# Per-sample adapters as a fifth contraction chunk instead of merging them into the weights, in front of a routed FFN

## What was changed

Nothing is merged. The base weights are split once, in setup (`base_hi`, `base_lo`), and so are B (`b_hi`, `b_lo`) and A, which TensorE turns first. For each pair of tiles TensorE makes the 128 inner products A x as 128 x 256 in `ps_lora` (12 matmuls of 256 columns); ScalarE copies them, times cond, to `lora_hi`, VectorE makes `lora_lo` from the same PSUM, and each tile's product gets a fifth chunk, `lora` times B. A tile thus takes 5 x 6 matmuls of 264 columns where it took 4 x 6; a batch takes 2 x 12 matmuls of 256 columns for the adapters where it took 4 x 6 of 264. `x` is split four tiles deep (it was two), and GpSimd loses `weigh`, `wb_low` and its share of `merged_low`.

```diff
-        x_hi = [sb(one, f"x_hi{i}", [P, KC, P], F32R) for i in range(2)]
+        x_hi = [sb(one, f"x_hi{j}", [P, 2, KC, P], F32R) for j in range(2)]
...
 # GpSimd, in a batch
-                    if t == TB - 1 and not last:
-
-                        weigh(pool, b + 2)
-                    if not (last and t == TB - 1):
-                        x_low(n + 1, t + 1)
-                    if t == TB - 1 and not last:
-                        merged_low(pool, b + 1, 2)
-                        wb_low(pool, b + 2)
+                    if not (last and t):
+                        x_low(n + TB - 1, t + TB - 1)
...
 # ScalarE
+            def lora_high(q, j, b):
+                wait(act, lora_done, q + 1)
+                wait(act, linear_done, 2 * q - 2)
+                act.activation(lora_hi[j][:].rearrange("p i t -> p (i t)"), ps_lora[:, 0:2 * P], ACT.Copy,
+                               scale=cond_sb[:, bass.ds(b, 1)]).then_inc(lora_hi_done, 1)
...
-                    if t == TB - 1 and not last:
-                        for k in range(KC):
-                            merged_high(b + 1, k)
-                        wb_high(b + 2)
+                    if t == 1:
+                        lora_high(2 * b + 1, 1, b)
+                    if t == 3 and not last:
+                        lora_high(2 * b + 2, 0, b + 1)
...
 # VectorE
-            def merge(b, k):
-                wait(vec, lora_done, b * KC + k + 1)
-                if not isinstance(b, int) or b:
-                    wait_merged_low(vec, b - 1, k)
-                vec.tensor_tensor(halves(merged[:, k, :]), ps_wb[:, :, 0:HALF], halves(base_sb[:, k, :]), ALU.add)\
-                    .then_inc(merged_done, 1)
+            def lora_low(q, j, b):
+                wait(vec, lora_hi_done, q + 1)
+                vec.scalar_tensor_tensor(lora_lo[j][:].rearrange("p i t -> p (i t)"), ps_lora[:, 0:2 * P],
+                                         cond_sb[:, bass.ds(b, 1)],
+                                         lora_hi[j][:].rearrange("p i t -> p (i t)").bitcast(F32),
+                                         ALU.mult, ALU.subtract).then_inc(lora_lo_done, 1)
...
-                    merge(b + 1, 0)
...
-                    merge(b + 1, 1)
+                lora_low(2 * b + 1, 1, b)
...
-                    merge(b + 1, 2)
...
-                    merge(b + 1, 3)
...
-                    merged_low(vec, b + 1, 0)
-                    merged_low(vec, b + 1, 1)
-                    merged_low(vec, b + 1, 3)
+                    lora_low(2 * b + 2, 0, b + 1)
                     linear_out(b * TB + 3, 3)
...
 # TensorE
+            def adapters(q, j):
+                wait(pe, x_lo_done, 2 * q + 2)
+                wait(pe, lora_lo_done, q)
+                for k in range(KC):
+                    last = split_product(ps_lora[:, 0:2 * P].rearrange("p (i t) -> p i t", i=2),
+                                         (a_hi[:, k, :], a_lo[:, k, :]),
+                                         (x_hi[j][:, :, k, :], x_lo[j][:, :, k, :]), k == 0, k == KC - 1)
+                last.then_inc(lora_done, 1)
+
+            def linear(n, b, t, first):
+                j, i = t // 2, t % 2
                 wait(pe, x_lo_done, n + 1)
                 wait(pe, xc_done, n - 1)
                 for k in range(KC):
+                    if first:
+                        pe.wait_ge(base_lo_done, k + 1)
+                    wide_product(ps_xc[i], (x_hi[j][:, i, k, :], x_lo[j][:, i, k, :]),
+                                 (base_hi[:, k, :], base_lo[:, k, :]), k == 0, False)
+                if first:
+                    pe.wait_ge(b_lo_done, 1)
+                if i == 0:
+                    wait(pe, lora_lo_done, 2 * b + j + 1)
+                wide_product(ps_xc[i], (lora_hi[j][:, i, :], lora_lo[j][:, i, :]), (b_hi, b_lo), False, True)\
+                    .then_inc(linear_done, 1)
...
-                    linear(n, b, t, last)
-                    if t < 2 and not last:
-                        adapters(b + 1, t)
+                    linear(n, b, t, t == 0 and not before and isinstance(n, int) and n == 0)
+                    if t == 0:
+                        adapters(2 * b + 1, 1)
                     if t == 2 and before == 2:
                         make_lists(b - 2)
                     if t == 2 and not last:
-                        adapters(b + 1, 3)
+                        adapters(2 * b + 2, 0)
```

More of the change, by code:

```diff
@@ L66, in adaln_moe @@
         setup = ExitStack()
-        SETUP = KC * D + 2 * KC * P + D + 2 * P + KC + 4 + KC * E2 + 64
+        SETUP = KC * D + KC * WIDE + 2 * KC * P + 2 * D + WIDE + 2 * P + KC + 4 + KC * E2 + 64
         sb(setup, "w_hi_before_setup", [P, WCOLS - SETUP], F32)
         base_nat = sb(setup, "base_nat", [P, KC, D], F32)
+        base_sb = sb(setup, "base_sb", [P, KC, WIDE], F32)
+        a_raw = sb(setup, "a_raw", [P, D], F32)
+        b_sb = sb(setup, "b_sb", [P, WIDE], F32)
         b_nat = sb(setup, "b_nat", [P, KC, P], F32)
@@ L96, in adaln_moe @@
         x_in = [sb(one, f"x_in{i}", [P, KC, P], F32) for i in range(2)]
-        x_hi = [sb(one, f"x_hi{i}", [P, KC, P], F32R) for i in range(2)]
[L98 to L113, removed]
+        x_hi = [sb(one, f"x_hi{j}", [P, 2, KC, P], F32R) for j in range(2)]
+        x_lo = [sb(one, f"x_lo{j}", [P, 2, KC, P], F32R) for j in range(2)]
+        base_hi = sb(one, "base_hi", [P, KC, WIDE], F32R)
+        base_lo = sb(one, "base_lo", [P, KC, WIDE], F32R)
+        a_hi = sb(one, "a_hi", [P, KC, P], F32R)
+        a_lo = sb(one, "a_lo", [P, KC, P], F32R)
+        b_hi = sb(one, "b_hi", [P, WIDE], F32R)
+        b_lo = sb(one, "b_lo", [P, WIDE], F32R)
+        lora_hi = [sb(one, f"lora_hi{j}", [P, 2, P], F32R) for j in range(2)]
+        lora_lo = [sb(one, f"lora_lo{j}", [P, 2, P], F32R) for j in range(2)]
         xc = [sb(one, f"xc{i}", [P, WIDE], F32) for i in range(2)]
@@ L142, in adaln_moe @@
         ps_xc = [ps(one, f"ps_xc{i}", [P, 2, D]) for i in range(2)]
-        ps_wb = ps(one, "ps_wb", [P, 2, D])
+        ps_lora = ps(one, "ps_lora", [P, D])
         ps_rank = ps(one, "ps_rank", [P, TB + 1, E])
@@ L169, in adaln_moe @@
         lora_in = sem("lora_in")
+        cond_in = sem("cond_in")
         small_in = sem("small_in")
@@ L181, in adaln_moe @@
         setup_step = sem("setup_step")
-        a_split = sem("a_split")
+        a_turned = sem("a_turned")
+        a_hi_done = sem("a_hi_done")
+        a_lo_done = sem("a_lo_done")
+        b_hi_done = sem("b_hi_done")
+        b_lo_done = sem("b_lo_done")
+        base_hi_done = sem("base_hi_done")
+        base_lo_done = sem("base_lo_done")
         c_sum = sem("c_sum")
@@ L188, in adaln_moe @@
         x_lo_done = sem("x_lo_done")
-        wb_done = sem("wb_done")
-        wb_hi_done = sem("wb_hi_done")
-        wb_lo_done = sem("wb_lo_done")
         lora_done = sem("lora_done")
[L193 to L197, removed]
+        lora_hi_done = sem("lora_hi_done")
+        lora_lo_done = sem("lora_lo_done")
         linear_done = sem("linear_done")
@@ L240, in adaln_moe @@
         y_scaled = sem("y_scaled")
-        LORA = 2 * 16
         SMALL = 3 * 16
@@ L256, in over_batches @@
             batch(B - 1, 2, True)
[L258 to L281, removed]
         def router_base_at(c):
@@ L328, in _ @@
             load(ident[:], consts[:, IDENT:IDENT + P], router_in)
+            load(cond_sb[:, 0:B], cond, cond_in)
+            load(a_raw[:], lora_a, a_in)
             load(b_nat[:], lora_bT.rearrange(chunks, k=KC), nat_in)
-            load(b_sb[:, 0:D], lora_b, lora_in)
-            load(cond_sb[:, 0:B], cond, lora_in)
-            load(a_raw[:], lora_a, a_in)
             load(base_nat[:], base_w.rearrange(chunks, k=KC), base_nat_in)
             load(bias_col[:], base_bT, base_nat_in)
+            load(x_in[0][:], x_tile(0), x_loaded[0])
             load(base_sb[:, :, 0:D], base_wT.rearrange(chunks, k=KC), base_in)
-            load(x_in[0][:], x_tile(0), x_loaded[0])
+            load(x_in[1][:], x_tile(1), x_loaded[1])
+            load(b_sb[:, 0:D], lora_b, lora_in)
             load(bias[:, 0:D], base_b.partition_broadcast(P), bias_in)
-            load(x_in[1][:], x_tile(1), x_loaded[1])
             load_weights(0, 0)
@@ L344, in _ @@
             sp.sem_inc(gates_stored, 16)
-            sp.wait_ge(x_lo_done, 1)
-            load(x_in[0][:], x_tile(2), x_loaded[0])
+            for n in range(2, TB):
+                sp.wait_ge(x_lo_done, n - 1)
+                load(x_in[n % 2][:], x_tile(n), x_loaded[n % 2])
             def batch(b, before, last):
@@ L350, in batch @@
                     n = b * TB + t
-                    if not (last and t >= TB - 3):
-                        wait(sp, x_lo_done, n + 2)
-                        load(x_in[(t + 3) % 2][:], x_tile(n + 3), x_loaded[(t + 3) % 2])
+                    if not last:
+                        wait(sp, x_lo_done, n + 3)
```

(117 more changed lines are left out.)

## What the kernel has to compute

```python
SCALING = 2.0
out  = einsum('btc,oc->bto', x, W_base) + b_base
h    = einsum('btc,erc->bter', x, As)                 # 8 adapters x rank 16 = 128 inner products
xc   = out + einsum('bter,eor,be->bto', h, Bs, cond) * SCALING

x_norm, c_norm = xc / max(|xc|, eps), centroids / max(|centroids|, eps)
logits = x_norm @ c_norm.T + xc @ w_route.T           # 8 experts
gates  = softmax over the two highest logits of a token
h      = gelu(einsum('bsd,edh->bseh', xc, w1) + b1)   # 256 hidden units an expert
y      = x + einsum('bse,bsed->bsd', gates, einsum('bseh,ehd->bsed', h, w2) + b2)
```

## Where the time went without the edit

| | us |
|---|---|
| median of 3 runs (509.37 to 511.42) | 511.27 |
| the profiled execution | 509.28 |
| its span | 507.5 |

### Profiler output for the unedited kernel

How to read it: one execution, slowest core, us unless ns; L and a number is a source line. 1 busy time by engine, 2 the same in 40 slices (tenths; PEclk the granted TensorE clock), 3 DMA queues, 4 the chain that set the end, 5 groups by cost and what they waited for, 6 DMA issues and landing times.

```text
span 507.5 us, 10527 instructions
## 1 busy us (share of the span) xinstructions
PE 410.4 (81%) x2900; PEld 373.9 (74%) x2900; DVE 338.8 (67%) x756; ACT 260.8 (51%) x611; POOL 343.7 (68%) x289
## 2 busy tenths in 40 slices
PE   3998696979786776168989889998988899899960
PEld 3997595969786675168868778887878798788850
DVE  3378889899999999745555555565545466456640
ACT  2247645455556544135555556565645566555550
POOL 0169869688897975644766776767766767767672
PEclk9999979799898977559999999999998999999995
DMA  7366665556556662144887986897877888778784
GB/s 267 106 193 205 203 209 169 167 165 215 145 201 181 208 207 91 23 127 118 177 160 152 152 141 131 163 152 130 158 132 125 153 144 148 143 148 160 117 159 61
DMA packets 36690, 78.71 MB, mean 155 GB/s; under 512 B 9248, under 2 KB 9632, under 8 KB 36016
## 3 DMA queue, kind: packets, MB, share of 16 engines
q0 software_dynamic: 16512, 39.64, 42.6%
q1 hardware_dynamic: 20144, 38.67, 24.6%
HBM read 50.90 MB, written 35.78 MB: 171 GB/s over the span
## 4 chain that ended last, share of the span: by engine, by line
DMA 32%; PE 20%; DVE 19%; issue 16%; ACT 4%; POOL 4%; POOLq 1%; SPq 1%; DVEq 1%; ACTq 0%
DMA out<-y_out,scatter_ix 15%; DMA rows<-xc_rows,gather_ix 14%; PE ps_xc L1038 7%; DVE merged_lo L273 5%; PE ps_wb L1038 3%; PE ps_rows L1149 2%; ACT y_out L659 2%; DVE xc L721 2%; DVE row_hot L805 1%; DVE merged L712 1%; POOL out L482 1%; DMA x_in<-in_xT 1%; DMA bias_col<-in_base_bT 1%; POOL rows L474 1%; DVE logits L740 1%
## 5 line engine op out<-in xcount | busy, mean ns | idle before, releaser
L482 POOL DMA_INDIRECT out<-y_out,scatter_ix x70 | 112.1, 1602 | 53.5 <-issue 25.8
L474 POOL DMA_INDIRECT rows<-xc_rows,gather_ix x76 | 77.9, 1024 | 33.2 <-issue 19.0
L1030 PE MATMUL ps_hid<-g_hi,w_hi 128*128 128x256 f32 x288 | 81.8, 284 | 2.2 <-DVE g_lo L979 2.2
L1031 PE MATMUL ps_hid<-g_lo,w_hi 128*128 128x256 f32 x288 | 81.5, 283 | 0.0
L1032 PE MATMUL ps_hid<-g_hi,w_lo 128*128 128x256 f32 x288 | 81.5, 283 | 0.0
L1038 PE MATMUL ps_xc<-merged_hi,x_hi 128*128 128x264 f32 x256 | 60.3, 321 | 25.2 <-DVE merged_lo L273 24.8
L973 DVE COPY gate_table<-rows 128x8 f32 (+1 forms) x74 | 13.9, 188 | 84.2 <-DMA rows<-xc_rows,gather_ix 80.1
L1149 PE MATMUL ps_rows<-ident,rows 128*128 128x128 f32 x296 | 45.7, 291 | 26.3 <-DMA rows<-xc_rows,gather_ix 26.0
L1038 PEld LDWEIGHTS ps_xc<-merged_hi,x_hi 128*128 128x128 f32 x256 | 45.1, 215 | 29.0 <-DVE merged_lo L273 24.5
L979 DVE TENSOR_TENSOR g_lo<-ps_rows,g_hi 128x512 fp32r<-128x512 f32 x74 | 48.3, 688 | 20.4 <-ACT g_hi L645 20.1
L1030 PE MATMUL ps_y<-w_hi,h_hi 128*128 128x512 f32 x144 | 60.2, 418 | 0.0
(11 more groups left out here) (131 smaller groups left out, 908.5 us busy)
## 6 DMA issues: line engine op xcount, KB each, us to landing
x_in<-in_xT SPq DMA_DIRECT2D x32, 256.0 KB, 4.3
w_raw<-in_weights SPq DMA_DIRECT2D x16, 512.0 KB, 4.8
xc_rows<-xc SPq DMA_DIRECT2D x32, 256.0 KB, 2.3
out<-in_x SPq DMA_DIRECT2D x30, 256.0 KB, 4.5
b_sb<-in_b SPq DMA_DIRECT2D x8, 256.0 KB, 4.2
rows<-xc_rows,gather_ix POOLq DMA_INDIRECT x76
out<-y_out,scatter_ix POOLq DMA_INDIRECT x70, 5.0
base_nat<-in_base_w SPq DMA_DIRECT2D x1, 1024.0 KB, 5.1
```

What stands on the lines that cost most here:

```text
L474: pool.indirect_dma_start(rows[a][:], None, xc_rows, bass.IndirectOffsetOnAxis(ap=gather_ix[a][:, 0:1], axis=0))\
L482: pool.indirect_dma_start(out, bass.IndirectOffsetOnAxis(ap=ix[a][:, 0:1], axis=0), y[a][:], None, compute_op=ALU.add).then_inc(scattered[ ...
L1030: pe.matmul(dst, sta[0], mov[0], start=start, stop=False)
L1031: pe.matmul(dst, sta[0], mov[1], start=False, stop=False)
```

## Measured

Change in run time: -3.5%.

The changed kernel takes 492.63 us (median of 4 runs, 491.4 to 496.44) where the kernel before, run beside it, takes 511.35 us: a ratio of 0.965, 95% interval 0.9588 to 0.9711. Its profiled execution took 493.05 us, with a span of 491.2 us.

A forecast was written before the change was run, and what follows sets the result against it. VectorE was taken to bound stage one at 23.2 us a batch, and TensorE after the change at 20.5; 2.7 us saved over about 6.5 batches made 17.5 us, giving 494 us, range 484 to 504.

The forecast's parts named there:

- the first link: Stage one of the kernel before: VectorE, busy 29.6 and 29.8 of 30 us, bounds it at 23.2 us a batch.
- VectorE loses 8.05 us a batch and then needs 16.6 us: Stage one, VectorE: three subtractions (5.25 us) and four merges (2.8 us) go, two `lora_low` add 1.4 us, from 23.2 us.
- TensorE becomes the new bound, at 20.5 us a batch: Stage one, TensorE: 144 wide matmuls for 120, 19.7 us at granted 0.94, plus 0.8 us for small matmuls.
- The waits for `merged_lo`, after which TensorE ran slow, go: Stage one, TensorE: waits vanish after which 18 matmuls took 4.33 us, 0.24 us each against 0.129 at full clock.
- 2.7 us a batch over 6.5 batches, nothing for setup: Stage one: 23.2 - 20.5 us saved over about 6.5 batches, 17.5 us; setup's lost adapter products and added splits counted nothing.
- stage two would not move: Stage two, after the routing: the prediction counted nothing for it.

## Afterwards

### Why the time was forecast nearly right, and by which wrong steps

The forecast was 494 us (484 to 504), faster; the change took 492.63 us, from 511.35. The direction and the first link, that VectorE's in-order queue held the batch of stage one, were right. Two of its later steps were not, and that the time came out so close is in part luck.

**The main cause: VectorE's queue held the batch, and GpSimd's merging beside it made VectorE's instructions long.** In the kernel before, VectorE is busy 29.6 of 30 us in stage one, but not with its own work alone. Its three subtractions of 128 x 528 from SBUF run at the same time as GpSimd's `merged_lo`, `wb_lo` and `x_lo`. Here is that place in one batch of the kernel before, the timeline of VectorE and of GpSimd (start us, us):

```profile
128.68 1.77 DVE L814 TENSOR_TENSOR col_hot<-iota_h,slot_col 128x1024 f16<-128x1024 f16 x1
130.37 5.24 DVE L273 TENSOR_TENSOR merged_lo<-merged,merged_hi 128x528 fp32r<-128x528 f32 x3
135.54 0.69 DVE L721 TENSOR_TENSOR xc<-ps_xc,bias 128x528 f32<-128x528 f32 x1
```

```profile
128.08 1.29 POOL L389 TENSOR_TENSOR x_lo<-x_in,x_hi 128x512 fp32r<-128x512 f32 x1
129.33 2.29 POOL L273 TENSOR_TENSOR merged_lo<-merged,merged_hi 128x528 fp32r<-128x528 f32 x1
131.57 1.77 POOL L268 TENSOR_TENSOR wb_lo<-wb,wb_hi 128x528 fp32r<-128x528 f32 x1
133.31 1.73 POOL L389 TENSOR_TENSOR x_lo<-x_in,x_hi 128x512 fp32r<-128x512 f32 x1
```

Three instructions on each engine, one step of about 1.75 us for each pair: they take turns. Taken singly in the trace, they end at 131.62 (GpSimd), 132.18 (VectorE), 133.35, 133.92, 135.05 and 135.61 us, so VectorE's always about 0.57 us behind GpSimd's, and GpSimd's 1.13 to 1.17 us behind VectorE's. Apart from each other they are short. Over the whole run before, VectorE's subtraction takes 694 ns at the least and 1783 ns in the median, while the sum of the same 528 columns that reads one operand from PSUM (`xc`) is never over 708 ns:

```profile
L273 DVE TENSOR_TENSOR merged_lo<-merged,merged_hi x25: 694/1783/1833, 19.0 to 179.3; 128x528 fp32r<-128x528 f32 x25
L273 POOL TENSOR_TENSOR merged_lo<-merged,merged_hi x7: 1303/1431/2289, 40.7 to 174.8; 128x528 fp32r<-128x528 f32 x7
```

```profile
L721 DVE TENSOR_TENSOR xc<-ps_xc,bias x32: 693/698/708, 30.5 to 200.4; 128x528 f32<-128x528 f32 x32
```

One by one over the five batches, 13 of the 15 subtractions ran beside a GpSimd instruction and took 1.77 to 1.82 us; the two that met none took 0.70 us. The 20 merges, which read one operand from PSUM, ran beside GpSimd instructions too and took 0.69 to 0.70 us.

The Trainium skill, "SBUF — State Buffer", section "Who interferes with whom", says that a VectorE instruction with two SBUF inputs contends with a GpSimd instruction that reads SBUF, and that one with at most one SBUF input (outside two-port modes) does not; the section "SBUF: two separate sides" calls it an exclusive lock for a whole instruction. The trace agrees, with 694 against 1783 ns for two SBUF inputs and 693 to 708 ns for one, and with ends that come in turn.

The runs on the chip show what that is worth. With GpSimd's three merging instructions a batch left out of the kernel before, and VectorE's left as they are, the mean of the subtraction fell from 1613 to 767 ns, the batch from 23.06 to 19.74 us and the time to 491.67 us (ratio 0.9646): as much as the whole change gains. With VectorE's three subtractions left out and GpSimd's kept, much of the waiting moved to other instructions (a one-hot went from 1214 to 1566 ns, GpSimd's norms from 1071 to 1604), and GpSimd, at 26.6 and 28.4 of 30 us, became the fuller of the two engines, on whose `x_lo` TensorE now waited; the batch came to 22.25 us and the time to 501.67 us (0.983, 0.9662 to 0.9998). With both left out it was 494.47 us (0.9705). The change takes both away, and what it puts in their place on VectorE, `lora_lo`, reads from PSUM and takes 0.476 us. VectorE, full before (29.6 and 29.8 of 30 us), is then busy 25.5 and 24.6 of 30 us, and the batch fell from 23.06 to 21.14 us, where the loop told below holds it.

**VectorE loses 8.05 us a batch and then needs 16.6 us:** this step was mis-sized in kind. Of the 5.25 us of subtractions about 3 x 0.7 = 2.1 us were VectorE's own and 3.1 us were spent waiting for GpSimd (2.9 us as a mean over five batches); with the subtractions alone left out VectorE's busy time fell by 2.6 us only, so most of that waiting turned up elsewhere. In the changed kernel, over five batches, VectorE's busy time fell from 22.4 to 17.7 us a batch, 4.7 us where the prediction had 8.05 - 1.4 = 6.65 us. Four small instructions of the routing (`inv_norm`, two of `logits`, `powers`) grew from 2.4 to 4.3 us a batch. The sign that the prediction passed over was a mean of 1800 ns for the subtraction beside 696 ns for the merge of the same 128 x 528.

**TensorE becomes the new bound, at 20.5 us a batch:** this was wrong, and that the batch came to 21.14 us is luck. A wide matmul (264 columns) took 0.122 us in the kernel after (24 in 2.93 us), so 120 of them take 14.6 us, the two adapter products 3.1 us and lists and ranks about 1.1 us: 18.8 us. The prediction had priced them from 24 in 3.09 us as at full clock, where the trace grants 0.96, and had then divided by the granted 0.94 once more. With 16 of the wide matmuls, 1.95 us, left out of a batch of the changed kernel, the batch shortened by 0.2 us only (491.13 us). What sets it is a loop through four in-order queues, read off the chain of waits: the load of a tile of `x` lands (4.5 us); ScalarE, which had that tile's `x_hi` at the head of its queue, can only then square the last tile of the batch before; GpSimd makes the norms; VectorE routes, and its `xc` of the third tile comes behind that; the sync queue stores that `xc` and only then issues the next load of `x`. From one such load to the next the chain takes 21.1 us (99.12 to 120.22 us), one batch. With the squares and the norms put ahead of the split of the tile that is being loaded, the batch fell to 19.72 us and the time to 485.35 us. So some 1.4 us a batch that the change had freed were held back by this order.

**The waits for `merged_lo`, after which TensorE ran slow, go:** this was right as a reading of the trace (granted clock 0.94 in two stretches before, 1.00 and 0.94 after) and worth little. With fillers that kept TensorE busy in the kernel before, its clock stood at 1.00 and the time did not move (ratio 1.0019, 0.9981 to 1.0056), since VectorE set the batch.

**2.7 us a batch over 6.5 batches, nothing for setup:** it was 1.92 us a batch over six, 11.5 us. Setup with the first batch gave 2.4 us, and the last batch with the routing behind it 2.9 us; the prediction had counted nothing and half a batch, 1.35 us. The sum, 16.8 us in the profiles, lies near the forecast 17.5 us because these errors cancel, which is luck too. That stage two would not move was right: 291.4 and 291.9 us.

Left open: how much of the change's own gain belongs to each engine, since neither part of the merging was put back into the changed kernel, and no run took VectorE's merges and subtractions away together with GpSimd's part kept. Nor do the runs show whether leaving out both parts is slower than leaving out GpSimd's alone: the profiled batches say so (20.67 and 19.74 us), but the second comes from the shortest of six executions, and the intervals of the two ratios overlap.

### What to carry to other kernels

Before counting an instruction's busy time as work that will go, compare its mean with the least of the same form: here what lay between them was waiting for a neighbour, and much of it moved to other instructions when the neighbour's work stayed. An engine that is 99% busy can be sped up without taking an instruction from it, by lightening the engine that runs beside it. The sums that read one operand from PSUM were not held up here; no run moved an operand there to see what that alone is worth. When a full engine is relieved, look for the next loop through the in-order queues before naming the next-busiest engine: a load placed ahead of work that doesn't need it cost 1.4 us a batch here.

### What the runs showed of the hardware that was not expected

VectorE and GpSimd took turns on SBUF operands in steps of about 1.75 us, with f32 subtractions of 0.69 to 0.71 us on VectorE and about 1.3 us on GpSimd when apart. Either engine can be the one held up: in the kernel without GpSimd's merging an `x_lo` that began at 121.06 us took 1.88 us, while the subtraction of VectorE beside it took 0.70 us. It holds for 16-bit operands too: the 128x1024 f16 one-hot `col_hot` took 1973 ns before and 1286 ns without GpSimd's merging, where four of the five had no GpSimd instruction beside them and took 1.21 us. Even GpSimd's norms of 128x4, 1.05 us as a rule, took up to 2.0 us in the kernel without VectorE's subtractions.
